# Self-attention stage: query/key stack of 128 rows in two halves of heads, three transfers on ScalarE's queue, zero-filling moved, zeros through TensorE

### What does this kernel compute?

```python
q = (x @ w_q.T).reshape(B, S, 16, d)      # x is layer-normed; S = 512, d = 8
k = (x @ w_k.T).reshape(B, S, 16, d)
v = (x @ w_v.T).reshape(B, S, 16, d)
q, k = _apply_rope(q, cos, sin), _apply_rope(k, cos, sin)
scores = jnp.einsum('bqhd,bkhd->bhqk', q, k) / math.sqrt(d)
coefs = jax.nn.softmax(scores, axis=-1)
coefs = jnp.where(causal[None, None], coefs, 0.0)
out = jnp.einsum('bhqk,bkhd->bqhd', coefs, v).reshape(B, S, H)
return out @ w_o.T
```

### What does the change do?

The stack tiles get 128 rows: 16 for each of the 8 dimensions, of which slots 0 to 5 of each eight are filled and two stay zero; rows 0 to 63 hold the even heads, rows 64 to 127 the odd ones, and the weights' columns are ordered to match. The two score matmuls of a unit read the two halves of rows. VectorE clears `s_k` and GpSimd `s_q` at the start; the clear of `s_vpad` now waits for the first norm. The three transfers of q's parts 1 and 2 are issued on ScalarE's queue, ahead of the activations for the cross-attention context. TensorE gets twelve 128x512 bf16 matmuls on zeros before its first wait.

```diff
--- before.py
+++ after.py
@@ -163,23 +163,32 @@
 SLOTS = len(QPART)
 
 
+ROWS, SIDE = 8, P // 2
+WARM = 12
+assert SLOTS <= ROWS and 2 * HD * ROWS == P
+
+
 class Stacks:
 
 
 
     def __init__(self, chip, ctx, qparts, kparts):
         self.qparts, self.kparts = qparts, kparts
-        self.qs = chip.sb(ctx, "s_q", [SLOTS * HD, B, H, S], BF16)
-        self.ks = chip.sb(ctx, "s_k", [SLOTS * HD, B, H, S], BF16)
+        self.qs = chip.sb(ctx, "s_q", [P, H // 2, S], BF16)
+        self.ks = chip.sb(ctx, "s_k", [P, H // 2, S], BF16)
         self.vpad = chip.sb(ctx, "s_vpad", [P, ST, H * (D + HD)])
-        self.stacked = chip.sem("s_stacked")
+        self.stacked, self.blank = chip.sem("s_stacked"), chip.sem("s_blank")
+
+    def clear(self, eng, tile):
+
+        eng.memset(tile[:].rearrange("p h s -> p (h s)").bitcast(F32), 0.0).then_inc(self.blank, 1)
 
     def stack(self, sp, which, part):
 
         parts, to, slots = ((self.qparts, self.qs, QPART), (self.kparts, self.ks, KPART))[which]
         for n in range(SLOTS):
             if slots[n] == part:
-                sp.dma_start(to[n::SLOTS, 0, :, :], parts[:, part, :]).then_inc(self.stacked, 16)
+                sp.dma_start(to[n::ROWS, :, :], parts[:, part, :]).then_inc(self.stacked, 16)
 
 
 def self_attention_inputs(chip, stacks, qstack_src, kstack_src, values):
@@ -193,6 +202,7 @@
         cos, sin = chip.sb(ctx, "a_cos", [P, S]), chip.sb(ctx, "a_sin", [P, S])
         prod_cos, prod_sin = chip.sb(ctx, "a_pc", [P, 2, S]), chip.sb(ctx, "a_ps", [P, 2, S])
         turned, rest = chip.sb(ctx, "a_turned", [P, 2, S]), chip.sb(ctx, "a_rest", [P, 2, S])
+        nothing, nothing_set = chip.sb(ctx, "a_nothing", [P, S], BF16), chip.sem("a_nothing_set")
         ln = LayerNorm(chip, ctx, "a_ln", chip.x, xn)
         x_here, w_here = chip.sem("a_x_here"), chip.sem("a_w_here")
         t_done, xnt_ready = chip.sem("a_t_done"), chip.sem("a_xnt_ready")
@@ -230,13 +240,16 @@
                 early.load_ctx(sp)
 
                 ready = (part1, part2, part3)
-                for which, part in ((1, 0), (0, 0), (1, 1), (1, 2), (0, 1), (0, 2)):
+                sp.wait_ge(stacks.blank, 2)
+                for which, part in ((1, 0), (0, 0), (1, 1), (1, 2)):
                     sp.wait_ge(ready[part], items.index((0, which)) + 1)
                     stacks.stack(sp, which, part)
 
             @block.vector
             def _(v):
 
+                v.memset(nothing[:], 0.0).then_inc(nothing_set, 1)
+                stacks.clear(v, stacks.ks)
                 v.wait_ge(x_here, 16)
                 ln.vector(v)
 
@@ -282,12 +295,19 @@
                                      bank[:, b, :], ACT.Copy).then_inc(v_out, 1)
                     a.wait_ge(rest_ready, n + 1)
                     a.activation(parts[:, 1, cols], rest[:, n % 2, :], ACT.Copy).then_inc(part2, 1)
+                a.wait_ge(stacks.blank, 2)
+                for part, ready in ((1, part2), (2, part3)):
+                    a.wait_ge(ready, items.index((0, 0)) + 1)
+                    stacks.stack(a, 0, part)
                 early.scalar_ctx(a)
 
             @block.gpsimd
             def _(g):
 
                 g.memset(early.vblk[:], 0.0).then_inc(early.x["zeroed"], 1)
+                stacks.clear(g, stacks.qs)
+
+                g.wait_ge(ln.ready, 1)
                 g.memset(stacks.vpad[:], 0.0)
                 for n, (b, which) in enumerate(items):
                     parts = kstack_src if which else qstack_src
@@ -302,6 +322,9 @@
             @block.tensor
             def _(pe):
 
+                pe.wait_ge(nothing_set, 1)
+                for _ in range(WARM):
+                    pe.matmul(bank[:, 7, :], nothing[:, 0:P], nothing[:], start=True, stop=True)
                 pe.wait_ge(w_here, 16 * 8)
                 pe.wait_ge(ln.ready, 1)
                 feature_major(pe, chip, xn, t_done)
@@ -388,12 +411,12 @@
 
                             pe.wait_ge(stacked, 16 * 2 * SLOTS)
                         for hh in range(2):
-                            h = 2 * hp + hh
                             if n >= 2:
 
                                 pe.wait_ge(expd, 2 * (n - 2) + hh + 1)
-                            pe.matmul(bank[:, 2 * (n % 2) + hh, :], qs[:, 0, h, qt * P:(qt + 1) * P],
-                                      ks[:, 0, h, :], start=True, stop=True).then_inc(scored, 1)
+                            side = slice(SIDE * hh, SIDE * (hh + 1))
+                            pe.matmul(bank[:, 2 * (n % 2) + hh, :], qs[side, hp, qt * P:(qt + 1) * P],
+                                      ks[side, hp, :], start=True, stop=True).then_inc(scored, 1)
                     if 2 <= n <= NU + 1:
                         u = n - 2
                         qt, hp, _ = at(u)
@@ -2387,12 +2410,13 @@
 
     c = np.ascontiguousarray
     f = np.float32
-    by_d = np.arange(D).reshape(H, HD).T.reshape(-1)
-    swap = by_d.reshape(HD, H)[np.arange(HD) ^ 1].reshape(-1)
+    by_d = np.arange(D).reshape(H // 2, 2, HD).transpose(1, 2, 0)
+    swap = by_d[:, np.arange(HD) ^ 1].reshape(-1)
+    by_d = by_d.reshape(-1)
     half = np.arange(HD // 2, dtype=f)
     inv_freq = (f(10000.0) ** (-(half * f(2.0) / f(HD)))).astype(f)
     ang = np.arange(S, dtype=f)[:, None] * inv_freq[None, :]
-    of_row = np.arange(D) // H
+    of_row = np.arange(D) % SIDE // (H // 2)
     cos, sin = np.cos(ang).astype(f).T[of_row // 2], np.sin(ang).astype(f).T[of_row // 2]
     sin = np.where((of_row % 2 == 0)[:, None], -sin, sin)
     k = np.arange(P)
```

### What does the profiler show before the change?

The page is one execution under the profiler, slowest core; times in us unless marked ns, Lnnn a source line. Parts: engine busy times, 40 slices in busy tenths (PEclk is TensorE's granted clock), DMA queues, the critical chain, the costliest instruction groups (busy, mean ns, idle before and its releaser), DMA issues. The chain is left out here.

```text
span 664.6 us, 6763 instructions; the slowest of 8 cores (659.1 to 664.6 us)
## 1 busy us (share of the span) xinstructions
PE 383.4 (58%) x1485; PEld 226.7 (34%) x1486; DVE 486.5 (73%) x1286; ACT 306.7 (46%) x687; POOL 301.4 (45%) x172
## 2 busy tenths in 40 slices
PE   2289899489580438677686778697766220000322
PEld 1157677347340324343433343444332120000111
DVE  4368778448576197988888897979796569995554
ACT  1257767224133558575866858575853220000011
POOL 5303500070041059697897889796989300001000
PEclk9769899859695858988998988887988765555555
DMA  3494000000000262507070606133340000001000
GB/s 84 118 303 130 3 1 2 1 0 1 0 0 2 45 210 54 201 19 237 2 254 0 234 21 194 62 104 153 79 176 0 1 8 2 0 6 14 1 0 8
DMA packets 23899, 45.40 MB, mean 68 GB/s; under 512 B 7354, under 2 KB 13619, under 8 KB 23731
## 3 DMA queue, kind: packets, MB, share of 16 engines
q1 hardware_dynamic: 23219, 44.82, 21.8%
q10 hardware_dynamic: 640, 0.16, 0.2%
HBM read 42.49 MB, written 0.39 MB: 65 GB/s over the span
## 5 line engine op out<-in xcount | busy, mean ns | idle before, releaser
L1510 POOL TENSOR_TENSOR m_read<-m_state,m_c_rep 128x1024 f32<-128x1024 f32 x64 | 149.1, 2351 | 27.6 <-DVE m_state L1495 27.5
L1426 PE MATMUL bank<-m_read,ident 128*128 128x512 f32 x256 | 135.6, 672 | 29.8 <-POOL m_read L1510 29.8
L1456 ACT ACTIVATE bank<-bank,w_a 128x256 f32<-128x256 f32 x256 | 101.8, 455 | 39.8 <-DVE m_state L1495 39.3
L1475 POOL TENSOR_TENSOR m_inp<-m_u_kept,m_b_rep 128x1024 f32<-128x1024 f32 x40 | 93.5, 2345 | 41.2 <-DMA m_b_rep<-m_rows 30.7
L1495 DVE TENSOR_TENSOR_SCAN m_state<-bank,m_state,m_inp 128x256 f32<-128x256 f32 x128 | 84.7, 729 | 10.1 <-ACT bank L1456 9.1
L1495 DVE TENSOR_TENSOR_SCAN m_state<-bank,m_inp 128x256 f32<-128x256 f32 x128 | 77.5, 670 | 13.6 <-POOL m_read L1510 7.0
L1426 PEld LDWEIGHTS bank<-m_read,ident 128*128 128x128 f32 x256 | 51.6, 212 | 93.5 <-issue 47.2
L448 DVE TENSOR_REDUCE s_top<-bank 128x1 f32<-128x512 f32 x64 | 43.9, 686 | 14.6 <-PE bank L395 13.4
L529 ACT ACTIVATE s_prob<-bank,s_shift 128x512 f32<-128x512 f32 x64 | 43.9, 687 | 22.7 <-DVE s_shift L455 22.6
L2105 PE MATMUL bank<-db_follow,db_below 77*77 77x512 f16 x2 | 1.3, 633 | 78.1 <-DVE db_follow L2048 76.1
L426 PE MATMUL bank<-s_probt,s_vpad 128*128 128x128 f32 x320 | 43.3, 285 | 0.0
(11 more groups left out here) (425 smaller groups left out, 775.6 us busy)
## 6 DMA issues: line engine op xcount, KB each, us to landing
m_b_rep<-m_rows SPq DMA_DIRECT2D x32, 512.0 KB, 9.8
m_c_rep<-m_rows SPq DMA_DIRECT2D x32, 512.0 KB, 9.1
w_taps<-in_mb_conv SPq DMA_DIRECT2D x1, 2048.0 KB
w_in_w<-in_mb_in SPq DMA_DIRECT2D x1, 1024.0 KB
s_k<-kparts SPq DMA_DIRECT2D x6, 128.0 KB
s_q<-qparts SPq DMA_DIRECT2D x6, 128.0 KB
w_out_w<-in_mb_out SPq DMA_DIRECT2D x1, 512.0 KB
w_xp_w<-in_mb_xp SPq DMA_DIRECT2D x1, 384.0 KB
```

The source lines that it names most:

```text
L1426: done = pe.matmul(self.chip.bank[:, SUM, :], self.chip.ident[:], m.read[:, q % READS, n % PAIR].rearrange("p c t -> p (c t)"), start=(n = ...
L1456: last = a.activation(self.half(DECAY + at % DECAYS, c), m.step[:, c], ACT.Exp, scale=m.w.a[:, k // CHUNKS, c, n:n + 1])
L1475: return eng.tensor_tensor(lanes(m.inp[:, q % INPUTS]), u.unsqueeze(1).broadcast_to([P, PAIR, NCH, CH]), over_channels(m.b_rep, p), ALU.mult)
L1510: g.tensor_tensor(m.read[:, q % READS], lanes(m.state[:, p]), over_channels(m.c_rep, p), ALU.mult)\
```

### How fast was the old version?

| | |
|---|---|
| time, median of 3 | 667.92 us (666.39 to 669.74) |
| profiled execution, its own time | 666.45 us |
| its span | 664.6 us |
| spans of the eight cores | 659.1 to 664.6 us |
| granted TensorE clock, mean of each core | 0.785 to 0.798 |
| busy shares of the span: PE, DVE, ACT, POOL | 58%, 73%, 46%, 45% |
| GpSimd's clear of `s_vpad`, in the timeline | 1.85 to 9.21 us |
| VectorE's first norm ready, TensorE's first transpose | 11.26 us, 11.41 us |
| first scores on TensorE | 34.65 us |
| last `mixt` of self-attention | 121.18 us |

### Faster or slower?

New time over old: 0.987, so faster.

The changed kernel took 658.58 us (median of 20; 656.44 to 667.27) against 667.75 us for the kernel before in the same runs: a ratio of 0.987, 95% interval 0.9853 to 0.9887. That is 9.2 us less by the two medians and 8.7 by the ratio, which leaves out the two of the twenty executions (666.74 and 667.27 us) in which one die ran at a lower clock. The forecast was 659.4 us.

The account below looks back on a forecast made before the run. It took one chain of norm, projection, rotation and transfers to bound the start, and a nearly always busy TensorE the 32 units. Savings of 1.2 + 1.3 + 2.8 + 3.2 = 8.5 us turn 667.9 into 659.4 us, range 655 to 664.

Parts of the forecast that it names:

- The units: 32 units of self-attention: overlapping score matmuls bring transposes about 0.2 us earlier, 6.4 us in all, half counted: 3.2 us.
- the rival that put 0.3 us per unit on it: 32 units: halves do not overlap, row switches cost TensorE about 0.3 us each; 672 us, chance of slower 0.04.
- The norm: Opening norm: moving GpSimd's `s_vpad` clear readies it early; TensorE starts once table `a_sin` lands at 10.1, saving 1.2 us.
- The clock: First projections: zeros raise TensorE's clock, which holds through the idle stretch; some 2 us shorter path, 1.3 us counted.
- The transfers: Last three q transfers before the first scores: ScalarE issues them about 2 us earlier; next block opens 2.8 us sooner.

### Why the prediction came out right in its total and wrong in its terms

The change took the kernel from 667.75 to 658.58 us. The main cause is the overlap of the two score matmuls of a unit: with both sent to the same 64 rows (odd heads then come from the even heads' rows), and nothing else altered, the kernel took 665.18 us, 6.6 us more. Of these, 4.4 us show inside the 32 units of the profiled executions; the rest lies outside them and is not explained. The second cause is the shape of the stack: its transfers land earlier, and with the new stack alone the first row maximum starts 3.1 us earlier on average (32.34 in place of 35.48). The forecast of 659.4 us was 0.8 us off, but that is in part luck: it was a sum of four terms, of which the one for the units was too small and the three ahead of the units were, in sum, too large.

**The units, counted as 3.2 us: mis-sized.** The prediction put the transposes 0.2 us earlier in each of 32 units, 6.4 us, and halved that because "VectorE becomes the limit soon". It didn't. A pair of units went from 4.70 to 4.37 us in the first half of the stage and to 4.27 in the second, 0.16 to 0.21 us per unit, and VectorE still stood idle for 6.0 us before its copies. The first four units gained nothing (8.1 us in both kernels). The stretch from the first row maximum to the last write of self-attention's result (`mixt`) became 5.4 us shorter as a mean over the cores. With both matmuls on the same 64 rows it was already 1.0 us shorter than before, so 4.4 us are the overlap's. The halving was the failed step: idle time of 10.0 us before the copies, against 6.4 us to be gained, was itself the sign that VectorE had room. The Trainium skill, page "TensorEngine Tiling (Array Packing)", section "Key Properties", says that different tiles can work in parallel and that a change of tiling mode drains the engine. The 0.32 us from scores to the next weight load, against 0.54, agree with the first; no run here prices the second, and the rival that put 0.3 us per unit on it failed.

**The norm, counted as 1.2 us: the mechanism was right, the effect at the scores was not.** The prediction said that VectorE's small steps wait for GpSimd's clear of the padded values. A four-column VectorE step took 4.28 us beside GpSimd's 7.36 us clear and 0.17 us without it; with the clear put back ahead of the norm it took 5.50 us and the kernel 662.9 us. TensorE's first transposes came 2.0 us earlier (means 11.41 and 9.43), held by the last table to land, as forecast. The opening of the second block gained nothing of it, as ScalarE's issues came in between (below). With all transfers on SyncE's queue the first scores came at 28.80 us, 1.7 us before those of the kernel with the new stack and the old norm (30.48). The Trainium skill, page "SBUF — State Buffer", section "SBUF: two separate sides", describes a port pair shared by GpSimd and by VectorE instructions of certain forms, which one of them holds for its whole instruction; the steps that end with the clear agree.

**The clock, counted as 1.3 us: wrong.** The prediction counted on zeros sent through TensorE to raise its clock for the first projections. They kept TensorE busy from 1.20 to 5.88 us, then it waited 3.74 us for the table, and the granted clock from 9 to 12 us was 0.50, its lower level of 1.2 GHz. The first projections took 1.92 us for two passes, as before. Without the zeros the kernel took 658.89 us, the same within the intervals.

**The transfers, counted as 2.8 us: wrong in its reason.** The prediction expected the scores earlier because ScalarE's queue issues three of the transfers sooner, at the price of a block that opens later. The price was paid: ScalarE's activation for the cross-attention context came at 25.30 us, behind the three issues, and the second block opened at 29.45 us on average, as late as before (29.63), though the projections had begun 2.0 us earlier. With those transfers on SyncE's queue the block opened at 27.65 us and the scores came 0.7 us earlier. So the queue did not help. What brought the transfers in was their shape. With the new stack alone, and its transfers issued at nearly the old times from the old queue, the core's transfers moved 196 GB/s in place of 146 from 24 to 28 us, and the scores started at 30.48 in place of 34.77 us on average. The prediction named "twice as many destination rows" only in passing. The Trainium skill, page "DMA: Bandwidth & Descriptors", section "Why a DMA increments its semaphore by 16 and not by 1", says that a copy is spread over the largest number of engines, 16 at most, that divides the outermost dimension of both sides: 8 destination rows, or 16 now. The busy share of the 16 engines, 0.50 and then 0.69, agrees in direction.

**What the prediction didn't see: the mask.** Ahead of the units it summed 5.3 us; the scores indeed came 5.3 us earlier (34.77 and 29.49), though not by its terms, but VectorE's first instruction of the block waits for the mask `s_keep`, issued when the block opens and landed 4.3 us later on the slowest core. That left 2.7 us at the first row maximum on average, and 1.4 us between the two profiled slowest cores. Loaded early, the mask let the maxima start 2.1 us and self-attention end 1.8 us earlier; the whole kernel took 658.11 us, which isn't told apart from 658.58.

So the units brought more than counted (5.4 us for 3.2), the stretch ahead less (2.7 us for 5.3), and the errors cancelled. The new stack alone, with neither early clears, zeros nor second queue, took 659.54 us against 666.51: ratio 0.9903, beside 0.987 for everything, with overlapping intervals. What the earlier norm won, ScalarE's issues gave back before the block opened. Of the 9.2 us between the medians, 8.1 are there when self-attention ends and 8.5 in the mean span of the eight cores. The last 0.4 us arise behind the stage, where the prediction expected nothing; the other 0.7 lie between that mean and the medians of the slowest core, and no run looked for them.

### What carries over to other kernels?

When two matmuls use at most 64 rows each and stand side by side in TensorE's queue, give them different halves of the rows; the gain per pair is at most the streaming time of one of them, here 0.16 to 0.21 us once the pipeline was full, and needs other engines that show more idle time per round than that. When the wait ahead of a block's first instruction is removed, read what the next engine's first instruction waits for, here a mask issued at the block's opening. For a copy between tiles, look at the busy share of the DMA engines: a share near one half, with transfers queued, can come from the number of rows it writes.

### What did the runs show of the hardware?

- With the overlap, two matmuls of 512 columns occupy TensorE for 0.39 us in all (0.60 without it), each still with its own PSUM bank.
- A VectorE clear of 2,048 f32 per row ran from 1.52 to 3.28 us in 1.76 us, beside GpSimd clears from 0.75 to 3.66 us, without the wait that the four-column steps of the norm show. So it isn't every VectorE instruction that waits for a GpSimd clear.
- TensorE's clock also falls within the units, after the pause in the middle of the stage, and for different times on different cores. In the kernel before, core 0, it was

```profile
78.00:82.00 4.00, 3.08 (x12) 2.24 (x13) 1.31 (x5) 3.64 (x11) 0.00 (x0) 0.61 0.00 0
82.00:86.00 4.00, 4.00 (x18) 2.95 (x18) 1.56 (x6) 1.61 (x5) 0.00 (x0) 0.53 0.02 4
```

  and on core 1 of the same execution

```profile
78.00:82.00 4.00, 3.01 (x12) 2.27 (x13) 2.85 (x10) 3.64 (x10) 1.80 (x4) 0.65 0.03 2
82.00:86.00 4.00, 4.00 (x31) 3.41 (x31) 2.81 (x8) 1.63 (x6) 0.00 (x0) 0.93 0.00 0
```

  The third column from the end is the granted clock; self-attention ended at 121.18 us on core 0 and at 119.70 on core 1, though their first row maxima were 0.3 us apart. A part of what the slowest core loses is chance of this kind.
- In the kernel without zeros the record shows a clock of 1.00 from 9 to 12 us while the projections ran at the half-rate pace (2.07 us for two passes). The record seems to begin with the first change of the clock, so at the start the matmuls' lengths are the better witness.
